# A padded tile, three reordered operations of the first head, and the fifth query weights split earlier, in a three-layer kernel on one core

### Which function is being tuned?

```python
# x: (2, 64, 512), ctx: (2, 1024, 256), mask: (2, 1024), all float32 but the mask
x = x + cross_attention(layernorm(x), ctx, mask, Wq, Wk, Wv, Wo)      # 16 heads of 128, 8 pairs
x = x + mamba_and_moe(layernorm(x), ...)                              # 8 experts of 2048
x = x + attention_and_moe(layernorm(x), ...)                          # 32 heads of 128; 33 experts of 256

# the attention inside the third layer, on 128 tokens
q = rope((h @ Wq).reshape(1, 128, 32, 128)); k = rope(...); v = ...    # Wq: (512, 4096)
attn = softmax(where(causal, q @ k.T / sqrt(128), -1e9))
x = resid + (attn @ v) @ Wo
```

### Which lines change?

It makes one small tile 128 bytes wide instead of 64, so that every tile declared after it starts at another address (a multiple of 128 bytes in the partition). On ACT it puts the table load and the wait for GpSimd's constants ahead of the wait for `x` and the issue of the mask. On DVE it puts the first head's `qpl` ahead of the wait for the mask and `madd`. In the third layer's attention it moves the high part of `wq_chunk(5)` ahead of `a_copy_pT(0)` on ACT, and its low part ahead of `a_max(2)` and `a_copy_pT(1)` on DVE.

```diff
-        bc_w = sb("bc_w", [P, 16])
+        bc_w = sb("bc_w", [P, 32])
...
+            nc.scalar.preload_act_table_set("natural_log_exp_and_others")
+            act.wait_ge(s_pool, 6)
             act.wait_ge(L["x"], 16)
             act.dma_start(mask8[:].rearrange("p b s -> p (b s)"), mask.to_broadcast([P, B * S2])).then_inc(L["mask"], 16)
-            nc.scalar.preload_act_table_set("natural_log_exp_and_others")
-            act.wait_ge(s_pool, 6)
             root(1, rs[:, 0:1], moments[:, 1:2], bias=epsc[:, 1:2])
...
             a_copy_T(1)
+            chunk_high(wq_chunk(5))
             a_copy_pT(0)
             a_copy_T(2)
             a_exp(1)
             a_copy_o(0)
             a_copy_pT(1)
-            chunk_high(wq_chunk(5))
             a_exp(2)
...
             cT_low(0, 1)
+            x_qp_(0)
             dve.wait_ge(L["mask"], 16)
             settled(V.tensor_scalar(madd, mask8, -MASKED, MASKED, ALU.mult, ALU.add))
-            x_qp_(0)
             cT_low(1, 0)
...
             a_normalise(1)
+            chunk_low(wq_chunk(5))
             a_max(2)
             a_copy_pT(1)
-            chunk_low(wq_chunk(5))
```

### What did one profiled run look like?

How to read it: one execution, slowest core, us unless ns; L and a number is a source line. 1 busy time by engine, 2 the same in 40 slices (tenths; PEclk the granted TensorE clock), 3 DMA queues, 4 the chain that set the end, 5 groups by cost and what they waited for, 6 DMA issues and landing times.

```text
span 631.4 us, 9380 instructions
## 1 busy us (share of the span) xinstructions
PE 619.3 (98%) x3222; PEld 502.4 (80%) x3222; DVE 515.5 (82%) x734; ACT 417.5 (66%) x547; POOL 11.6 (2%) x24
## 2 busy tenths in 40 slices
PE   7999999999999999999999999998999999999997
PEld 6888999998986788888888888675666788888886
DVE  5776666656887999999999996897767999999996
ACT  4655554446474978887788875537465887787874
POOL 1000000001300000000000000000000000000000
PEclk9999999999999999999999999999999999999999
DMA  8562222200942999999998999675735799999990
GB/s 329 203 282 81 83 83 83 83 29 22 390 182 105 341 342 359 344 335 360 342 352 344 341 361 336 229 281 182 256 134 197 283 340 369 347 364 348 362 343 23
DMA packets 26661, 160.53 MB, mean 254 GB/s; under 512 B 3344, under 2 KB 3472, under 8 KB 10768
## 3 DMA queue, kind: packets, MB, share of 16 engines
q1 hardware_dynamic: 26496, 159.99, 68.0%
q10 hardware_dynamic: 144, 0.26, 0.2%
HBM read 159.97 MB, written 0.26 MB: 254 GB/s over the span
## 4 chain that ended last, share of the span: by engine, by line
PE 90%; DVE 4%; ACT 2%; DMA 2%; issue 2%; DVEq 0%; ACTq 0%
PE PS L453 23%; PE PS L455 22%; PE PS L454 22%; PE PS L927 4%; PE PS L825 2%; PE PS L541 2%; PE PS L476 2%; PE PS L864 2%; DVE ring_low L1458 1%; DMA spare<-in_mask 1%; PE PS L1002 1%; PE PS L704 1%; PE PS L773 1%; PE PS L900 1%; ACT high L1058 1%
## 5 line engine op out<-in xcount | busy, mean ns | idle before, releaser
L1458 DVE TENSOR_TENSOR ring_low<-ring,high 128x2048 fp32r<-128x2048 f32 (+1 forms) x139 | 280.7, 2020 | 4.0 <-ACT high L1058 3.8
L1058 ACT CAST high<-ring 128x2048 fp32r<-128x2048 f32 (+1 forms) x137 | 232.6, 1702 | 8.5 <-PE PS L818 3.8
L453 PE MATMUL PS<-high,nTl 128*128 128x512 f32 x296 | 123.4, 417 | 2.5 <-DVE ring_low L1458 2.5
L454 PE MATMUL PS<-high,nTh 128*128 128x512 f32 x296 | 116.9, 395 | 0.0
L455 PE MATMUL PS<-ring_low,nTh 128*128 128x512 f32 x296 | 116.9, 395 | 0.0
L453 PE MATMUL PS<-high,hTl 128*128 128x512 f32 x182 | 72.2, 397 | 0.0
L455 PE MATMUL PS<-ring_low,hTh 128*128 128x512 f32 x182 | 72.1, 396 | 0.0
L454 PE MATMUL PS<-high,hTh 128*128 128x512 f32 x182 | 72.0, 395 | 0.0
L455 PEld LDWEIGHTS PS<-ring_low,nTh 128*128 128x128 f32 x296 | 55.7, 188 | 13.6
L453 PEld LDWEIGHTS PS<-high,nTl 128*128 128x128 f32 x296 | 55.7, 188 | 13.4 <-issue 2.7
L454 PEld LDWEIGHTS PS<-high,nTh 128*128 128x128 f32 x296 | 55.9, 189 | 10.1
(11 more groups left out here) (292 smaller groups left out, 1005.1 us busy)
## 6 DMA issues: line engine op xcount, KB each, us to landing
ring<-in_w SPq DMA_DIRECT2D x64, 1024.0 KB, 4.8
ring<-in_gu SPq DMA_DIRECT2D x33, 1024.0 KB, 7.0
ring<-in_dn SPq DMA_DIRECT2D x33, 512.0 KB, 6.8
ring<-in_wq SPq DMA_DIRECT2D x8, 1024.0 KB, 4.9
ring<-in_wo SPq DMA_DIRECT2D x8, 1024.0 KB, 4.8
qk_sb<-in_qk SPq DMA_DIRECT2D x8, 640.0 KB, 3.9
vo_sb<-in_vo SPq DMA_DIRECT2D x8, 640.0 KB, 3.9
ring<-in_in_w SPq DMA_DIRECT2D x4, 1024.0 KB, 8.6
```

What stands on the lines that cost most here:

```text
L453: mm(dst, sl, mh, start=start, stop=False, **kw)
L454: mm(dst, sh, mh, start=False, stop=False, **kw)
L1058: nc.scalar.copy(high[:, c % HIGHS, 0:n], ring[:, c % SLOTS, 0:n]).then_inc(hi_ready, 1)
L1458: return V.tensor_tensor(dst, src, hi.bitcast(F32), ALU.subtract)
```

### How fast was the old version?

| what | value |
|---|---|
| median of 3 runs | 633.98 us (633.26 to 635.39) |
| profiled execution, its own time | 633.16 us |
| its span in the profile | 631.4 us |
| PE busy | 619.3 us (98%), 3222 matmuls |
| DVE, ACT busy | 515.5 us (82%), 417.5 us (66%) |
| chain that ended last | PE 90%, DVE 4%, ACT 2%, DMA 2%, issue 2% |
| granted TensorE clock | 0.9 or more of full speed in every slice |

### Faster or slower?

The edit saved 0.84% of the run time.

| | before | after |
|---|---|---|
| median | 633.62 us (633.16 to 635.39, 4 runs) | 628.65 us (628.52 to 629.12, 4 runs) |
| ratio | | 0.9916, 95% interval 0.9898 to 0.9934 |
| profiled execution, its span | 631.4 us | 626.8 us |
| PE, DVE, ACT busy | 619.3, 515.5, 417.5 us | 617.0, 515.2, 417.5 us |

The account below looks back on a forecast made before the run. The prediction took PE to bound the kernel nearly everywhere. From 633.98 us it took 0.6 at the start, 1.8 in the attention and nothing for alignment, giving 631.6 us, range 629.7 to 633.2 us.

Parts of the forecast that it names:

- the premise that the change can win only where PE stands idle: Whole kernel: PE carries the chain nearly everywhere, so gains only in the first 20 us and once in third-layer attention.
- the term for the tiles' new addresses: Matmuls throughout: tiles at and off a multiple of 128 bytes are read in 282 ns alike, so nothing was counted.
- the attention's term: Third layer's attention, before the fifth query product: 2.04 us of PE idling saved, less 0.25 us, so 1.8 us.
- The start's term: Start of the kernel: of the list before the first head's exponential only qpl's 0.69 us goes; 0.6 us counted.
- The rival: Third layer's attention: DVE's delays cost PE over 2.04 us, mask also later; about 635.5 us; slower given chance 0.04.

### Why was the prediction wrong?

What it had right: PE is full nearly everywhere, and the largest part of the gain comes where PE stood idle. The main cause of the gain is the one it named, the fifth query weights of the third layer's attention (units counted from zero): with only their high and low parts moved up, the kernel took 631.07 us (ratio 0.9955), and the product that waited for them starts 0.36 us after the start of the transposes before it instead of 2.64 us. That is 2.28 us of the 5.0. The start of the kernel gives about 0.6 us, and the tiles' addresses 1.5 to 2 us.

The step that failed first is the premise that the change can win only where PE stands idle, and with it the term for the tiles' new addresses: "Alignment. I count nothing." That term rested on two groups of matmuls, one reading a tile 64 bytes off a multiple of 128 and one not, with the same mean length of 282 ns. With only the small tile widened, and no order changed, the kernel took 631.84 us, ratio 0.9963; its profiled span was 629.9 us instead of 631.4. The expert step of the second layer takes 6.013 us instead of 6.040, that of the third 4.409 instead of 4.427: 1 ns for each of the 24 or 18 products of a step in the mean, though from one product to the next the distance between starts changed by anything from 8 ns less to 10 ns more. Three things hid it. The two groups compared differed in the operand that streams through PE; the one that PE loads as its weights lay in `ring_low` for both, and in the second layer it is for the most part the loaded weights' addresses that matter. The tiles behind the small one leave a remainder of 512 bytes of 448 before and of 0 after. With the four tiles that PE loads as weights in the expert products (nTh, nTl, hTh, hTl) alone moved to remainder 0 the steps took 6.024 and 4.400 us, and with them alone kept at 448 in the changed kernel 6.033 and 4.418 us. Then, the end of a matmul's row is modelled, and the pace is in the starts. And 1 ns looks like nothing until it is multiplied: over 1,400 products of 512 columns read those four tiles, and PE is hardly ever idle between them, so that the end gets all of it.

Nor is it the multiple of 128 bytes as such. With the weights' tiles of the changed kernel pushed to 64 bytes off such a multiple, at remainders of 64 and 192 of 512, and the tiles behind them at 128, the kernel took 627.62 us and its steps 6.007 and 4.375 us, faster than with the whole change. What the runs show is that the pace depends on the layout of several tiles together: in the third layer, moving all other tiles from 448 to 0 saves 8 ns a step with the weights at 448 and costs 9 ns with them at 0. Why is open.

The Trainium skill, "TensorE: Matmul & The Clock Gate", in Part 2, "Step-by-step: what each phase is for", says that loading the next tile's weights takes no SBUF read bandwidth from the running matmul. No run here measures that bandwidth. What they show is that the tiles that hold the weights are not without effect on the pace: moving nothing but the weights' tiles changed a full step of the second layer by 16 to 20 ns, 0.3%. The same page of the Trainium skill, in Part 1, "Wait — 56ns, not 53.3ns?", gives 215.7 ns from start to start for back-to-back matmuls of 512 columns at the 2.4 GHz level. The products here, at a granted clock of 1.00, start 233.2 ns apart in the mean over 23 of a second-layer step's 24 before and 232.2 after (the first, at about 320, left out). The measurement decides: some 17 ns a product are there beyond the page's figure, and the change of addresses takes 1 ns of them away.

The second miss is the size of the attention's term, 1.8 us, where it measured 2.28. One part: the wait of 2.04 us was taken from the idle column, which counts from the modelled end of the transposes, 0.60 us after their start, though the next product can start 0.36 us after it. From start to start the wait cost 2.28 us. The other part: 0.25 us were taken off for a delay of the copy before the value product, because the low part now stands ahead of it on DVE. The delay did not come: from the query product of unit 4 to that value product it is 8.24 us before and 8.25 after. The four row maxima that now stand behind the low part do start 1.75 us later in this stretch, as forecast, but they follow one another at 0.21 us and the copy behind them still ran in time.

The start's term, 0.6 us, was about right. In the two profiled executions it is 0.39, but the two context halves happened to be rounded 0.6 and 0.9 us later in the one after. Over the four profiled executions with the old order the first probabilities' transposes start at 19.11 to 19.66 us, mean 19.33, and over the four with the new one at 18.61 to 18.84, mean 18.73: 0.60. The path was the one forecast: only the 0.69 us of `qpl` left DVE's list ahead of the first exponential.

The rival, that a nearly full DVE would hand the maximum and the copy on too late, did not happen; after the move PE waits 0.3 us in all for the split weights of this attention, 2.3 before.

### What carries over to other kernels?

Where one engine runs without a gap, add up changes of a nanosecond: before an effect is put at zero, take the distance between the same instruction in two far steps, not the mean length of a row. The address of a tile is a parameter worth a few builds (with one and the same order of work 630.58, 628.65 and 627.62 us, 0.5% between the worst and the best), but try several remainders, and measure, since a round number was not the best. To move a piece of work up, look for an idle row of the right length on the engine that runs it, and read the gain from start to start.

### What did the runs show of the hardware?

The pace of back-to-back products on PE depends slightly on where the tiles lie in the partition. One step of 24 products and 4 transposes took 6.040, 6.033, 6.024, 6.013 and 6.007 us with the same instructions and five layouts, repeating to 2 ns in kernels with the same layout (6.040, 6.040 and 6.038 at the old, 6.013 and 6.013 at the new). A step of 18 products and 2 transposes took 4.427, 4.418, 4.400, 4.409 and 4.375 us in the same five layouts: it does not follow the same order. The lengths of VectorE's and ScalarE's rows showed nothing of it: the 139 splits on DVE take 2020 ns in the mean and the 137 on ACT 1702 ns, before and after.
